# Reciprocals, two differences and a normalisation change engines in a four-layer kernel

## The chip, the cores and the metric

The kernel runs on one core of a Trainium2 chip, as one program of about 300,000 instructions. A core has five engines that run beside each other, each with its own list of instructions in a fixed order: TensorE (matrix products; PE in the rows, PEld for its weight loads), VectorE (DVE), ScalarE (ACT), GpSimd (POOL) and SyncE (SP), which here only issues DMAs. Engines wait for each other by semaphores. The time is what the device needs for one execution, in microseconds (us); lower is better. A number is the median of several runs.

## The reference

Four layers, each with a residual sum over a group-normalised input: window attention, a Fourier layer with a feed-forward part, a layer of gates and transfer functions, and a state-space scan. x is (2, 128, 128, 128) in f32. The change touches the third layer and the end of the fourth:

```python
# layer 3 of 4: T = 16 steps of a recurrence, per pixel and channel
forget_gate = sigmoid(x_ri @ Wf + bf + 2.0); input_gate = sigmoid(x_ri @ Wi + bi)
delta = softplus(x_ri @ Wd + bd) * 0.1
mag = sqrt(Ar ** 2 + Ai ** 2 + 1e-08)
scale = 0.95 * sigmoid(mag) / (mag + 1e-08)
Ar = Ar * scale; Ai = Ai * scale
def step(h_r, h_i):
    Ah_r = Ar * h_r - Ai * h_i
    Ah_i = Ar * h_i + Ai * h_r
    return fg_r * Ah_r + inp_r, fg_i * Ah_i + inp_i
# layer 4 of 4, behind the scan
y = (y - mean(y)) * rsqrt(var(y) + 1e-5) * ln_w + ln_b
y = y * silu(z)
out = x + y @ W_out.T
```

## The kernel before

The program is a row of seven stages, each a block of its own with a barrier behind it: first statistics, attention (`layer0`), Fourier layer (`layer1`), gates (`layer2`), convolution, scan, and `gate`. All data is f32, 128 partitions wide.

`layer2` computes the recurrence in closed form. Its loop has NP = 16 passes of 1024 pixels for both images' channel halves; a tile is 128x512, 128x1024 or 128x2048. `l2_orders` writes the order of the named steps by hand, for VectorE (v), ScalarE (a), TensorE (p) and GpSimd (g); a step of pass n may stand among those of pass n-1 or n+1. Each step signals its engine's semaphore once, so `V_(n, "sum")` is the count at which VectorE's step `sum` of pass n is done; `mine()` makes each VectorE step wait for the one before it. The steps that matter here:

- `m2`, `mag`, `sg`, `sc`, `Ar`, `Ai`: squared size, its root, the sigmoid of that, the scale, and the scaled A. Before the change the division by mag + 1e-8 is done on ScalarE: `lnm` takes a logarithm and `exm` the exponential of its negative, into `den`.
- `tau`, `A2`, `fp`, `del`, `D`: trace and determinant of a step's matrix, and D = 1 + del - tau. 1/D is done on ScalarE by `lnD` and `exD`, in `r`.
- `t2`, `t4`, `t8`, `t16` with `u4`, `u8`, `u16`: powers by squaring; ScalarE does the squares (`tau2`, `dd`, `d4`, `t2q`, `d8`, `t4q`, `t8q`).
- `PT`, `RQ`, `Mr`, `Mi`: p times the two parts of A (tiles q and rq), then the difference and the sum of their halves.
- `bef`, `Mf`, `ali`, `sum`: weights, products and the result; `ali` is the product of p and r, `sum` that of p and q. `st0` to `st3` are the statistics of the result for the next layer.
- GpSimd has `w` (softplus times input gate) and `ro` (the residual sum).

`gate` works in 64 blocks of 512 pixels with one list of (kind, block) for all engines. A kind lags behind the loads by a fixed number of blocks: the two halves of y are added on GpSimd (`ya`, L1919), their statistics taken on VectorE (`st`, `sq` once for eight blocks), y is normalised on ScalarE (`nr`, L1976), transposed on TensorE (`tp`) and scaled on ScalarE (L1968); z comes from TensorE and a silu on ScalarE (`zz`, L1987); GpSimd multiplies both (`zg`, L1915), TensorE applies W_out (`op`), VectorE adds x (`out`, L2001).

Of the kernel before, what the change touches and what calls it, by code (L numbers as in the profile page):

```python
# [9 lines left out]
ALU = mybir.AluOpType  # L10
ACT = mybir.ActivationFunctionType
# [805 lines left out]
def l2_orders(NP):  # L817
# [3 lines left out]
    v += [(k, 0) for k in "m2 sc Ar Ai".split()]  # L821
    for n in range(NP):
        nxt = n + 1 < NP
        v += [(k, n) for k in "p q fs tau A2 fp del D t2 bxr bxi u4 t4".split()]
        v += [("m2", n + 1)] * nxt
        v += [(k, n) for k in "inp u8 t8 PT RQ Mr Mi u16 t16 a b be y al bef Mf".split()]
        v += [(k, n + 1) for k in ("sc", "Ar", "Ai")] * nxt
        v += [("st%d" % k, n - 1) for k in range(4)] * (n > 0)
        v += [(k, n) for k in ("ali", "sum")]
# [3 lines left out]
    a += [(k, 0) for k in ["q", "mag", "lnm", "exm", "sg"] + gates + xn + ["Aq"]]  # L833
    for n in range(NP):
        nxt = n + 1 < NP
        a += [("q", n + 1)] * nxt
        a += [(k, n) for k in "tau2 dd d4 t2q d8 t4q".split()]
        a += [("mag", n + 1)] * nxt + [("lnD", n)] + [("lnm", n + 1)] * nxt
        a += [("exD", n)] + [("exm", n + 1)] * nxt + [("t8q", n)]
        a += [(k, n + 1) for k in ["sg"] + gates + xn + ["Aq"]] * nxt  # L840
# [3 lines left out]
    for n in range(NP):  # L844
        g += [("ro", n - 1)] * (n > 0)
        g += [("w", n + 1)] * (n + 1 < NP)
# [4 lines left out]
def layer2(nc, pool, ps, d, I, xin, xout):  # L851
# [10 lines left out]
    with ExitStack() as ctx:  # L862
# [3 lines left out]
        mvp, dm, tiny = ph.buf("mvp", 4, 2), ph.buf("dm", 4), ph.buf("tiny", 1)  # L866
# [7 lines left out]
        t4, t8 = fs, t2  # L874
# [6 lines left out]
        c_ld, w_ok, b_mm, b_ok, dve_s, act_s, pe_s, pool_s, mv_a, mv_mm, dm_ok, hm_ok = ph.sems(12)  # L881
# [9 lines left out]
        with nc.Block() as block:  # L891
# [87 lines left out]
            def _(e):  # L979
# [6 lines left out]
                for name, n in order_a:  # L986
# [8 lines left out]
                    elif name == "lnD":  # L995
                        act.wait_ge(dve_s, V_(n, "D"))
                        nc.scalar.activation(r, r, ACT.Ln).then_inc(act_s, 1)
                    elif name == "exD":
                        act.wait_ge(act_s, A_(n, "lnD"))
                        nc.scalar.activation(r, r, ACT.Exp, scale=-1.0).then_inc(act_s, 1)  # L1000
                    elif name == "lnm":
                        act.wait_ge(act_s, A_(n, "mag"))
                        act.wait_ge(dve_s, V_(n - 1, "Ai"))
                        nc.scalar.activation(den, m2, ACT.Ln, bias=tiny).then_inc(act_s, 1)
                    elif name == "exm":
                        act.wait_ge(act_s, A_(n, "lnm"))
                        nc.scalar.activation(den, den, ACT.Exp, scale=-1.0).then_inc(act_s, 1)
# [52 lines left out]
            def _(e):  # L1060
# [5 lines left out]
                for name, n in order_g:  # L1066
                    i = n % 2
                    if name == "w":
                        pl.wait_ge(act_s, A_(n, "s3"))
                        pl.wait_ge(dve_s, V_(n, "sc"))  # L1070
                        tt(flat(sp[i]), flat(sp[i]), ALU.mult, flat(g))
                    elif name == "ro":
                        pl.wait_ge(dve_s, V_(n, "sum"))
                        pl.wait_ge(res_ld[i], 64 * (n // 2 + 1))
                        tt(flat(out), flat(out), ALU.add, res[i].rearrange("p a b c -> p (a b c)"))

            @block.vector
            def _(e):
# [23 lines left out]
                nc.vector.memset(tiny, 1e-8)  # L1102
# [15 lines left out]
                for name, n in order_v:  # L1118
                    i = n % 2
                    if name == "m2":  # L1120
                        v.wait_ge(act_s, A_(n, "q"))
                        stt(m2, qa[:, 0, :], 1e-8, qa[:, 1, :], T, T)
                    elif name == "sc":
                        v.wait_ge(act_s, A_(n, "sg"))
# [52 lines left out]
                    elif name == "Mr":  # L1177
                        tt(q[:, 0, :], q[:, 0, :], S, rq[:, 1, :])
                    elif name == "Mi":
                        tt(q[:, 1, :], q[:, 1, :], T, rq[:, 0, :])  # L1180
# [7 lines left out]
                    elif name == "be":  # L1188
                        v.wait_ge(act_s, A_(n, "exD"))
# [5 lines left out]
                    elif name == "bef":  # L1195
                        stt(rq, f[i], 0.5, two(be), M, M)
# [663 lines left out]
def gate(nc, pool, ps, d, I, xin, xout):  # L1860
# [12 lines left out]
    with ExitStack() as ctx:  # L1873
# [9 lines left out]
        with nc.Block() as block:  # L1883
# [72 lines left out]
            def _(e):  # L1956
# [5 lines left out]
                for kind, n in order:  # L1962
# [7 lines left out]
                    elif kind == "nr":  # L1970
                        k, i = divmod(n, GR)
                        act.wait_ge(rc, 2 * k + 2)
                        y = yr[n % NY]
                        for a in range(4):
                            at = 4 * i + a
                            t = nc.scalar.activation(y[:, a, :], y[:, a, :], ACT.Identity, bias=mvr[k % 3][:, at, 0:1],  # L1976
                                                     scale=sdr[k % 3][:, at:at + 1])
                        t.then_inc(nrm, 1)
# [12 lines left out]
            def _(e):  # L1991
# [5 lines left out]
                for kind, n in order:  # L1997
                    if kind == "out":
                        v.wait_ge(op_mm, n + 1)
                        v.wait_ge(out_st[n % 3], 16 * (n // 3))  # L2000
                        nc.vector.tensor_tensor(outr[n % 3], xr[n % NX], op[n % 2], ALU.add).then_inc(o_dv, 1)  # L2001
                    elif kind == "st":
# [10 lines left out]
                    elif kind == "sq":  # L2013
# [4 lines left out]
                        v.wait_ge(rc, 2 * n + 1)  # L2018
                        m = mvr[n % 3][:, :, 0]
                        nc.vector.scalar_tensor_tensor(out=m, in0=m, scalar=-1.0, in1=sdr[n % 3], op0=ALU.mult,  # L2020
                                                       op1=ALU.mult).then_inc(rc, 1)
# [114 lines left out]
```

## Time and profile before

| | |
|---|---|
| median of 3 runs | 17436.13 us |
| runs | 17430.39 to 17439.26 us |
| the profiled execution | 17436.13 us, span 17434.3 us |
| PE, PEld | 14999.7 us (86%), 10888.3 us (62%) |
| DVE | 15172.8 us (87%) |
| ACT | 14292.4 us (82%) |
| POOL | 11441.1 us (66%) |
| DMA | 1801.57 MB, mean 103 GB/s |

The span runs from the first to the last instruction of one execution. The shares are busy time over the whole span; the scan alone takes the time from about 5.7 to 17.07 ms. Where the two touched stages lie is seen from their lines in time: `layer2` from about 4230 to 5140 us, `gate` from about 17080 us to the end.

### The profile page before, as it was taken

The page shows a single profiled execution, that of the slowest core. Times are in us where ns is not written, and L with a number is a line of the kernel's source. Part 1 is how long each engine was busy: PE and PEld are TensorE (multiplying, and loading weights), DVE is VectorE, ACT ScalarE, POOL GpSimd, SP SyncE. Part 2 cuts the span into 40 slices and gives each one's busy share as a digit, 9 for nine tenths or more (in the row PEclk, how much of TensorE's full clock was granted, in tenths as well). Part 3 has the DMA queues.
Part 4 walks back from the last instruction along what each step waited for, and adds up shares of the span by engine and source line. Part 5 has one row for each costly group of instructions (what it writes and reads, how often), then busy time and mean ns, then how long its engine had stood idle before and what let it go on. Part 6 is the DMA issues. An engine that isn't in the chain of part 4 may idle for free. (4 is left out here: it accounts for less than half of the span.)

```text
span 17434.3 us, 303249 instructions
## 1 busy us (share of the span) xinstructions
PE 14999.7 (86%) x109786; PEld 10888.3 (62%) x109786; DVE 15172.8 (87%) x19332; ACT 14292.4 (82%) x28231; POOL 11441.1 (66%) x7881
## 2 busy tenths in 40 slices
PE   8999999997349788888888888888888888888888
PEld 5666666673113566666676676666666666666664
DVE  6777777347989899999999999999999999999995
ACT  5666666334545899999999999999999999999998
POOL 1111111000110799999999999999999999999998
PEclk9999999888679999999999999999999999999999
DMA  1000000112224333333333433333333333334336
GB/s 64 12 16 16 12 16 12 62 38 64 68 59 160 138 122 122 116 120 120 124 133 134 134 131 127 133 125 122 122 118 120 120 126 131 134 134 133 128 125 243
DMA packets 810527, 1801.57 MB, mean 103 GB/s; under 512 B 201328, under 2 KB 432208, under 8 KB 803280
## 3 DMA queue, kind: packets, MB, share of 16 engines
q1 hardware_dynamic: 809040, 1782.17, 30.4%
q8 instruction: 881, 14.43, 0.3%
q14 instruction: 606, 4.96, 0.1%
HBM read 1505.11 MB, written 276.82 MB: 102 GB/s over the span
## 5 line engine op out<-in xcount | busy, mean ns | idle before, releaser
L1832 DVE TENSOR_TENSOR_SCAN sc_h<-ps,sc_dBu 128x512 f32<-128x512 f32 x8192 | 9441.6, 1203 | 419.1 <-ACT ps L1699 396.4
L1803 POOL TENSOR_TENSOR sc_dBu<-sc_du,sc_Bb 128x2048 f32<-128x2048 f32 x2048 | 9310.9, 4546 | 9.0 <-DMA sc_Bb<-BD 7.6
L1699 ACT ACTIVATE ps<-sc_de,sc_A 128x512 f32<-128x512 f32 x8192 | 5920.5, 772 | 205.9 <-DVE sc_h L1832 195.6
L1666 PE MATMUL ps<-base,sc_h 128*128 128x128 f32 x32768 | 4637.4, 281 | 1493.9 <-DVE sc_h L1832 645.9
L1764 ACT ACTIVATE sc_hs<-ps,sc_CT 128x256 f32<-128x256 f32 x12288 | 5176.7, 553 | 154.9 <-PE ps L1666 115.3
L1666 PEld LDWEIGHTS ps<-base,sc_h 128*128 128x128 f32 x32768 | 3585.2, 142 | 2576.6 <-DVE sc_h L1832 2242.3
L1678 PE MATMUL ps<-base,sc_hs 128*128 128x128 f32 x32768 | 4344.7, 276 | 0.9 <-ACT sc_Yd L1771 0.4
L1678 PEld LDWEIGHTS ps<-base,sc_hs 128*128 128x128 f32 x32768 | 3704.4, 142 | 602.9 <-issue 496.2
L449 DVE CUSTOM_DVE_ANT_0 l_T<-ps,l_rel 128x512 f32<-128x512 f32 x2048 | 1329.0, 686 | 840.8 <-PE ps L357 840.8
L302 POOL TENSOR_SCALAR l_nm<-l_mx 128x1 f32<-128x1 f32 x1024 | 270.7, 279 | 2531.7 <-DVE l_mx L449 2531.7
L416 ACT ACTIVATE l_P<-l_T,l_nm 128x1024 f32<-128x1024 f32 x1024 | 1176.8, 1149 | 319.4 <-POOL l_nm L302 319.4
L366 PEld LDWEIGHTS ps<-base,l_P 128*128 128x128 f32 x8192 | 880.5, 141 | 828.4 <-issue 720.8
L1844 DVE TENSOR_TENSOR sc_hs<-ps,sc_CT 128x512 f32<-128x512 f32 x2048 | 1342.7, 665 | 1.9 <-PE ps L1666 0.5
L1064 POOL TENSOR_TENSOR l_sp<-l_sp,l_g 128x2048 f32<-128x2048 f32 x16 | 72.4, 4527 | 1780.1 <-ACT l_sp L1026 1161.4
L366 PE MATMUL ps<-base,l_P 128*128 128x128 f32 x8192 | 1135.4, 281 | 37.4 <-DVE l_PT L457 36.2
L357 PE MATMUL ps<-l_k,l_q 32*128 32x512 f32 x4096 | 1161.6, 644 | 0.8 <-DVE l_mx L449 0.7
L421 ACT COPY l_PT<-ps 128x512 f32<-128x512 f32 x1024 | 594.7, 581 | 383.2 <-PE ps L366 383.2
L1797 POOL TENSOR_TENSOR sc_state<-sc_h,sc_E 128x4 f32<-128x4 f32 x2045 | 421.9, 206 | 489.9 <-DVE sc_h L1832 472.7
L457 DVE COPY l_PT<-ps 128x512 f32<-128x512 f32 x1024 | 702.3, 686 | 8.7 <-PE ps L366 8.7
L1786 POOL TENSOR_TENSOR sc_du<-sc_de,sc_u 128x2048 f32<-128x2048 f32 x128 | 582.4, 4550 | 170.6 <-ACT sc_de L1739 170.2
L1811 POOL TENSOR_TENSOR sc_dBu<-sc_dBu,sc_state 128x4 f32<-128x4 f32 x1984 | 398.1, 201 | 288.5 <-DVE sc_h L1832 3.0
L1643 PE MATMUL ps<-sc_X,sc_dtw 8*128 8x512 f32 x1024 | 577.8, 644 | 4.8 <-ACT sc_tmp L1732 2.7
(252 smaller groups left out, 14651.6 us busy)
## 6 DMA issues: line engine op xcount, KB each, us to landing
sc_Bb<-BD SPq DMA_DIRECT2D x2048, 512.0 KB, 6.2
sc_u<-U SPq DMA_DIRECT2D x256, 512.0 KB, 4.6
Y<-sc_Yt SPq DMA_DIRECT2D x256, 512.0 KB, 3.3
U<-cv_u SPq DMA_DIRECT2D x32, 2048.0 KB, 13.1
sc_Yt<-Y SPq DMA_DIRECT2D x128, 512.0 KB, 8.6
gt_y<-Y SPq DMA_DIRECT2D x128, 512.0 KB, 8.6
l_raw<-in_x SPq DMA_DIRECT2D x72, 288.0 KB, 4.3
st_x<-in_x SPq DMA_DIRECT2D x8, 2048.0 KB, 15.6
```

What stands on the lines that cost most here:

```text
L357: t = nc.tensor.matmul(p[:, i, :].rearrange("p (a b) -> p a b", a=2), Qb[qo % NO][hp, wj, :], kp[hp, :, wj * 128:wj * 128 + 256], start=Tr ...
L366: t = nc.tensor.transpose(PTp[g4][:, g * 128:(g + 1) * 128], Pb[x % 4][:, c:c + 128], d["ident"])
L416: nc.scalar.activation(Pb[x % 4], Tb[x % 4], ACT.Exp, bias=nm[:, p % 4, x % 2:x % 2 + 1], scale=-1.0, accum_out=rsum[Q % 4][:, x % 4:x % 4 ...
L449: t = nc.vector.tensor_tensor_reduce(Tb[(2 * x + i) % 4][:, 512 * o:512 * o + 512], slot[no % 2][:, i, :], rel[:, Q % 2, h, 512 * o:512 * ...
L457: nc.vector.tensor_copy(PT[x % 8][:, 4:8, :].rearrange("p a b -> p (a b)"), PTp[1]).then_inc(pt_d, 1)
L1666: t = nc.tensor.transpose(hT[g][:, j, h * 128:(h + 1) * 128], h_[:, h, k * 128:(k + 1) * 128], d["ident"])
L1678: t = nc.tensor.matmul(y[h][:, k * 128:(k + 1) * 128], hs[x % 3][:, k, h * 128:(h + 1) * 128], d["ident"], start=(m == 0 and k == 0), stop ...
L1699: nc.scalar.activation(dA[q % 3], de[n % 2][:, h, s0 * SL:(s0 + 1) * SL], ACT.Exp, scale=par[pno(n) % 2][3][:, h, m:m + 1]).then_inc(ex_do ...
L1764: t = nc.scalar.mul(hs[x % 3][:, k, :], hT[g][:, k % 2, :], ct[:, 4 * s0 + k, 8 + m:9 + m])
L1803: nc.gpsimd.tensor_tensor(dBu[x % 3], du[n % 2][:, :, s0 * SL:(s0 + 1) * SL].unsqueeze(1).broadcast_to([128, 2, 2, SL]), Bb[x % NBB].unsqu ...
L1832: nc.vector.tensor_tensor_scan(hr[P % 3][:, x % 2, h, ::step], dA[(2 * x + h) % 3][:, ::step], dBu[P % 3][:, x % 2, h, ::step], 0.0, ALU.m ...
L1844: nc.vector.tensor_tensor(hs[x % 3][:, 2 * g:2 * g + 2, :], hT[g], c, ALU.mult).then_inc(ev_v, 1)
```

## The change

In `layer2` the four ScalarE steps that formed reciprocals by logarithm and exponential go. VectorE forms `den` = m2 + 1e-8 with one scalar addition and inverts it (`ra`), and inverts D (`rD`), each with its reciprocal instruction. `Mr` and `Mi` go from VectorE to GpSimd, ahead of `w` of the next pass. `D` and `st0` to `st3` stand at other places of VectorE's list, and `w` waits for `D` of the pass before instead of its own `sc`. In `gate` the normalisation `nr` goes from ScalarE to VectorE, as four scalar instructions (subtract the mean, multiply by the inverse deviation) in place of four activations; the small product that formed the negative scaled mean goes.

```diff
@@ l2_orders
-    v += [(k, 0) for k in "m2 sc Ar Ai".split()]
+    trans = "den ra sc Ar Ai".split()
+    v += [(k, 0) for k in ["m2"] + trans]
-        v += [(k, n) for k in "p q fs tau A2 fp del D t2 bxr bxi u4 t4".split()]
+        v += [(k, n) for k in "p q fs tau A2 fp del t2 bxr bxi u4 t4".split()]
         v += [("m2", n + 1)] * nxt
-        v += [(k, n) for k in "inp u8 t8 PT RQ Mr Mi u16 t16 a b be y al bef Mf".split()]
+        v += [(k, n) for k in "inp u8 t8 PT RQ".split()]
+        v += [(k, n + 1) for k in ("den", "ra")] * nxt
+        v += [("st%d" % k, n - 1) for k in range(4)] * (n > 0)
+        v += [(k, n) for k in "u16 D rD t16 a b be y al bef Mf".split()]
         v += [(k, n + 1) for k in ("sc", "Ar", "Ai")] * nxt
-        v += [("st%d" % k, n - 1) for k in range(4)] * (n > 0)
...
-    a += [(k, 0) for k in ["q", "mag", "lnm", "exm", "sg"] + gates + xn + ["Aq"]]
+    a += [(k, 0) for k in ["q", "mag", "sg"] + gates + xn + ["Aq"]]
...
-        a += [("mag", n + 1)] * nxt + [("lnD", n)] + [("lnm", n + 1)] * nxt
-        a += [("exD", n)] + [("exm", n + 1)] * nxt + [("t8q", n)]
-        a += [(k, n + 1) for k in ["sg"] + gates + xn + ["Aq"]] * nxt
+        a += [(k, n + 1) for k in ["mag", "sg"] + gates[0:4]] * nxt
+        a += [("t8q", n)]
+        a += [(k, n + 1) for k in gates[4:] + xn + ["Aq"]] * nxt
...
         g += [("ro", n - 1)] * (n > 0)
+        g += [(k, n) for k in ("Mr", "Mi")]
         g += [("w", n + 1)] * (n + 1 < NP)
@@ layer2, GpSimd
                     if name == "w":
                         pl.wait_ge(act_s, A_(n, "s3"))
-                        pl.wait_ge(dve_s, V_(n, "sc"))
+                        pl.wait_ge(dve_s, V_(n - 1, "D"))
                         tt(flat(sp[i]), flat(sp[i]), ALU.mult, flat(g))
+                    elif name == "Mr":
+                        pl.wait_ge(dve_s, V_(n, "RQ"))
+                        tt(q[:, 0, :], q[:, 0, :], ALU.subtract, rq[:, 1, :])
+                    elif name == "Mi":
+                        tt(q[:, 1, :], q[:, 1, :], ALU.add, rq[:, 0, :])
@@ layer2, VectorE
+                    elif name == "den":
+                        v.wait_ge(act_s, A_(n, "sg"))
+                        mine()
+                        nc.vector.tensor_scalar(den, m2, 1e-8, None, T).then_inc(dve_s, 1)
+                    elif name == "ra":
+                        mine()
+                        nc.vector.reciprocal(den, den).then_inc(dve_s, 1)
...
+                    elif name == "rD":
+                        mine()
+                        nc.vector.reciprocal(r, r).then_inc(dve_s, 1)
...
                     elif name == "bef":
+                        v.wait_ge(pool_s, G_(n, "Mi"))
                         stt(rq, f[i], 0.5, two(be), M, M)
@@ gate, ScalarE
-                    elif kind == "nr":
-                        k, i = divmod(n, GR)
-                        act.wait_ge(rc, 2 * k + 2)
-                        y = yr[n % NY]
-                        for a in range(4):
-                            at = 4 * i + a
-                            t = nc.scalar.activation(y[:, a, :], y[:, a, :], ACT.Identity, bias=mvr[k % 3][:, at, 0:1],
-                                                     scale=sdr[k % 3][:, at:at + 1])
-                        t.then_inc(nrm, 1)
@@ gate, VectorE
+                    elif kind == "nr":
+                        k, i = divmod(n, GR)
+                        v.wait_ge(rc, k + 1)
+                        y = yr[n % NY]
+                        for a in range(4):
+                            at = 4 * i + a
+                            t = nc.vector.tensor_scalar(y[:, a, :], y[:, a, :], mvr[k % 3][:, at, 0:1],
+                                                        sdr[k % 3][:, at:at + 1], ALU.subtract, ALU.mult)
+                        t.then_inc(nrm, 1)
...
-                        v.wait_ge(rc, 2 * n + 1)
-                        m = mvr[n % 3][:, :, 0]
-                        nc.vector.scalar_tensor_tensor(out=m, in0=m, scalar=-1.0, in1=sdr[n % 3], op0=ALU.mult,
-                                                       op1=ALU.mult).then_inc(rc, 1)
```

VectorE in `layer2`, from the second of the products PT and RQ to the weights, before the change. l_rq<-l_p,l_A is RQ, l_q<-l_q,l_rq 128x1024 x2 are Mr and Mi, l_u is u16, l_fp is t16:

```order
L1090 TENSOR_TENSOR l_rq<-l_p,l_A 128x2048
L1090 TENSOR_TENSOR l_q<-l_q,l_rq 128x1024 x2
L1090 TENSOR_TENSOR l_u<-l_u,l_t 128x1024
L1094 SCALAR_TENSOR_TENSOR l_fp<-l_d,l_sq 128x1024
L1094 SCALAR_TENSOR_TENSOR l_be<-l_tau,l_u 128x1024
```

The same place after it; l_den<-l_m is den, the two reciprocals are ra and rD, l_r<-l_del,l_tau is D:

```order
L1086 TENSOR_TENSOR l_rq<-l_p,l_A 128x2048
L1121 TENSOR_SCALAR l_den<-l_m 128x512
L1124 RECIPROCAL l_den<-l_den 128x512
L1208 BN_STATS base<-l_out 128x6 x4
L1086 TENSOR_TENSOR l_u<-l_u,l_t 128x1024
L1090 SCALAR_TENSOR_TENSOR l_r<-l_del,l_tau 128x1024
L1180 RECIPROCAL l_r<-l_r 128x1024
L1090 SCALAR_TENSOR_TENSOR l_fp<-l_d,l_sq 128x1024
L1090 SCALAR_TENSOR_TENSOR l_be<-l_tau,l_u 128x1024
```

Two instructions went from this place to GpSimd, three new ones and five moved ones came. GpSimd's list for a pass in the middle after the change (before it, it holds only the first and the last row, by turns):

```order
L1055 TENSOR_TENSOR l_out<-l_out,l_res 128x2048
L1055 TENSOR_TENSOR l_q<-l_q,l_rq 128x1024 x2
L1055 TENSOR_TENSOR l_sp<-l_sp,l_g 128x2048
```

VectorE in `gate`, one block in the middle, after the change; before it the same rows stand there without that of gt_y<-gt_y,gt_mv,gt_sd, which was an activation on ScalarE:

```order
L1992 TENSOR_TENSOR gt_o<-gt_x,ps 128x512
L1999 TENSOR_SCALAR gt_y<-gt_y,gt_mv,gt_sd 128x256 x4
L2007 BN_STATS gt_bs<-gt_y 128x6 x4
L2011 BN_AGGR gt_mv<-gt_bs 128x2 x4
```

The four normalising instructions stand between the output sum of an older block and the statistics of a younger one.

## Rows read from the trace of the kernel before

**Rows 1.** Busy time by stretch: start:end, length, busy us of each engine (instructions), clock, DMA.
```profile
4647.50:4702.20 54.70, 19.50 (x60) 5.23 (x58) 52.64 (x39) 30.36 (x36) 9.05 (x2) 0.63 0.26 69
...
17200.00:17240.00 40.00, 37.97 (x135) 18.59 (x134) 21.59 (x84) 39.94 (x71) 40.00 (x18) 1.00 0.98 356
```
**Rows 2.** GpSimd's product in the gate: its line (ns min/median/max, first and last start), two rows.
```profile
L1915 POOL TENSOR_TENSOR gt_z<-gt_z,gt_g x64: 2347/2361/2386, 17122.7 to 17426.1; 128x1024 f32<-128x1024 f32 x64
...
17205.61 2.36 POOL L1915 TENSOR_TENSOR gt_z<-gt_z,gt_g 128x1024 f32<-128x1024 f32 x1
...
17210.24 2.36 POOL L1915 TENSOR_TENSOR gt_z<-gt_z,gt_g 128x1024 f32<-128x1024 f32 x1
```
**Rows 3.** Third layer in order of time, one pass: start us, us, engine, line, instruction.
```profile
4608.55 2.29 DVE L1090 TENSOR_TENSOR l_rq<-l_p,l_A 128x2048 f32<-128x2048 f32 x1
...
4610.88 2.48 DVE L1090 TENSOR_TENSOR l_q<-l_q,l_rq 128x1024 f32<-128x1024 f32 x2
...
4613.39 1.23 DVE L1090 TENSOR_TENSOR l_u<-l_u,l_t 128x1024 f32<-128x1024 f32 x1
...
4627.00 0.69 DVE L1094 SCALAR_TENSOR_TENSOR l_den<-l_sg,l_den 128x512 f32<-128x512 f32 x1
...
4627.84 4.53 POOL L1064 TENSOR_TENSOR l_sp<-l_sp,l_g 128x2048 f32<-128x2048 f32 x1 [41.02 <-DVE l_den L1094]
```
**Rows 4.** Scalar instructions of VectorE over SBUF, by line, and one pair in time.
```profile
L741 DVE TENSOR_SCALAR l_xn<-l_xn,base x8: 1330/1338/1347, 3115.4 to 3609.7; 128x2048 f32<-128x2048 f32 x8
...
L1995 DVE TENSOR_SCALAR gt_wzs<-gt_wz,base x2: 345/348/352, 17083.0 to 17083.2; 128x256 f32<-128x256 f32 x2
...
17082.96 0.61 DVE L1995 TENSOR_SCALAR gt_wzs<-gt_wz,base 128x256 f32<-128x256 f32 x2 [7.52 <-DMA gt_lnp<-in_lnp]
```
**Rows 5.** VectorE's reciprocals: one line, and a group (busy us, mean ns).
```profile
L797 DVE RECIPROCAL l_f<-l_f x64: 3333/3341/3343, 3426.5 to 4212.7; 128x512 f32<-128x512 f32 x64
...
L2017 DVE RECIPROCAL gt_sd<-gt_sd 128x32 f32<-128x32 f32 x8 | 2.8, 353 | 27.6 <-ACT gt_sd L1981 27.6
```
**Rows 6.** Third layer, tile p: the products with r, and the sums with q.
```profile
L1090 DVE TENSOR_TENSOR l_p<-l_p,l_r x16: 2291/2359/5331, 4301.1 to 5122.2; 128x2048 f32<-128x2048 f32 x16
L1090 DVE TENSOR_TENSOR l_out<-l_p,l_q x16: 2291/2293/2294, 4306.4 to 5124.6; 128x2048 f32<-128x2048 f32 x16
```
**Rows 7.** GpSimd in order of time, the second w.
```profile
4299.74 4.51 POOL L1064 TENSOR_TENSOR l_sp<-l_sp,l_g 128x2048 f32<-128x2048 f32 x1 [43.72 <-DVE l_den L1094]
```
**Rows 8.** Third layer in order of time, the start of the first pass.
```profile
4236.74 1.28 ACT L1004 ACT_TABLE_LOAD   x1
...
4240.72 1.28 ACT L1011 ACT_TABLE_LOAD   x1
...
4254.23 2.29 DVE L1090 TENSOR_TENSOR l_p<-l_xn,ps 128x2048 f32<-128x2048 f32 x1 [9.43 <-ACT l_xn L1032]
```
**Rows 9.** Third layer in order of time, the square of tau, and del.
```profile
4591.29 1.05 ACT L983 ACTIVATE l_sq<-l_tau 128x1024 f32<-128x1024 f32 x1
4591.56 1.22 DVE L1090 TENSOR_TENSOR l_del<-l_fp,l_A 128x1024 f32<-128x1024 f32 x1
```
**Rows 10.** Gate in order of time: VectorE's statistics and output sum of one block.
```profile
17210.31 1.41 DVE L2007 BATCH_NORM_STATS2 gt_bs<-gt_y 128x6 f32<-128x256 f32 x4 [2.25 <-POOL gt_y L1919]
...
17212.05 0.65 DVE L2001 TENSOR_TENSOR gt_o<-gt_x,ps 128x512 f32<-128x512 f32 x1
```
**Rows 11.** Gate, L2015: its line, then two of its eight instructions and GpSimd's beside them.
```profile
L2015 DVE TENSOR_SCALAR gt_sd<-gt_mv x8: 464/481/7404, 17110.8 to 17377.2; 128x32 f32<-128x32 f32 x8
...
17141.30 2.36 POOL L1915 TENSOR_TENSOR gt_z<-gt_z,gt_g 128x1024 f32<-128x1024 f32 x1
...
17143.22 0.48 DVE L2015 TENSOR_SCALAR gt_sd<-gt_mv 128x32 f32<-128x32 f32 x1
...
17258.49 7.40 DVE L2015 TENSOR_SCALAR gt_sd<-gt_mv 128x32 f32<-128x32 f32 x1
...
17263.50 2.35 POOL L1919 TENSOR_TENSOR gt_y<-gt_y 128x1024 f32<-128x1024 f32 x1
```

More of the change, by code:

```diff
@@ L865, in layer2 @@
         WGs, bgb, pk, hm = ph.buf("wgs", 2, 3, 128), ph.buf("bgb", 6, 2), ph.buf("pk", 2, 2, 2), ph.buf("hm", 128)
-        mvp, dm, tiny = ph.buf("mvp", 4, 2), ph.buf("dm", 4), ph.buf("tiny", 1)
+        mvp, dm = ph.buf("mvp", 4, 2), ph.buf("dm", 4)
         xc, res, bas = ph.bufs(2, "xc", 2, 2 * N), ph.bufs(2, "res", 2, 2, N), ph.bufs(2, "bas", 2 * N)
@@ L880, in layer2 @@
         bank = [ps[:, i, :] for i in range(8)]
-        c_ld, w_ok, b_mm, b_ok, dve_s, act_s, pe_s, pool_s, mv_a, mv_mm, dm_ok, hm_ok = ph.sems(12)
+        c_ld, w_ok, b_mm, b_ok, eps_ok, dve_s, act_s, pe_s, pool_s, mv_a, mv_mm, dm_ok, hm_ok = ph.sems(13)
         xc_ld, res_ld, bas_ld = ph.sems(2), ph.sems(2), ph.sems(2)
@@ L994, in _ @@
                         nc.scalar.activation(m2, m2, ACT.Sqrt).then_inc(act_s, 1)
[L995 to L1007, printed above, removed]
                     elif name == "sg":
@@ L1101, in _ @@
                 nc.vector.tensor_scalar(bg[:, 0:2], bg[:, 0:2], 2.0, None, T)
-                nc.vector.memset(tiny, 1e-8)
                 nc.vector.tensor_copy(nk[0:64, 0, :], kern[0:64, 2, :])
@@ L1122, in _ @@
                         stt(m2, qa[:, 0, :], 1e-8, qa[:, 1, :], T, T)
+                    elif name == "den":
[5 more added lines that the diff above has]
+                        nc.vector.reciprocal(den, den).then_inc(dve_s, 1)
                     elif name == "sc":
-                        v.wait_ge(act_s, A_(n, "sg"))
                         stt(den, sg, 0.95, den, M, M)
@@ L1176, in _ @@
                         stt(r, de, 1.0, tau, T, S)
[L1177 to L1180, printed above, removed]
+                    elif name == "rD":
+                        mine()
+                        nc.vector.reciprocal(r, r).then_inc(dve_s, 1)
                     elif name == "t16":
@@ L1188, in _ @@
                     elif name == "be":
-                        v.wait_ge(act_s, A_(n, "exD"))
                         stt(be, be, 2.0, r, T, M)
```

## The prediction, made before the changed kernel ran

> **What bounds the kernel now.** I read the page first, then a table of busy time by stretch, then the groups of instructions by line, then single rows in order of time. The change touches two of the seven stages: the third layer, sixteen passes of one loop from 4235 us on, and the last stage, the gate, the final 350 us. The page's busy shares are averages over all seven, so the two have to be read alone. In one pass of the third layer's loop, 54.7 us long, VectorE is busy 52.64 us, ScalarE 30.36 and GpSimd 9.05 [rows 1]. The 2.06 us left over are gaps of some 0.04 us behind each VectorE instruction. So VectorE alone sets the pass, and what is put on it or taken from it there counts in full, 16 times. In 40 us of the gate [rows 1] ScalarE is busy 39.94, GpSimd 40.00, TensorE 37.97 us, and the DMA share is 0.98, while VectorE is busy 21.59. Four resources are full there at once; VectorE has room. GpSimd takes 4.63 us from one product (L1915) to the next, with one sum between and no gap (17205.61 to 17210.24, rows 2). Over the stage its 64 products start from 17122.7 to 17426.1 us [rows 2]: 303.4 / 63 = 4.82 us a block.
>
> **Third layer, time added to VectorE and taken off it.** The two differences Mr and Mi leave VectorE. The pair starts at 4610.88 and what follows at 4613.39 [rows 3]: minus 2.51 us a pass. The new den is a scalar addition over 128x512. The trace has no such row; between 0.348 us for 256 columns and 1.338 for 2048 [rows 4] the line gives 0.49, with a gap of 0.04 (4608.55 + 2.29 to 4610.88, rows 3) 0.53. The new ra is a reciprocal over 128x512, which the trace has: 3.341 us [rows 5], 3.38 with its gap. The new rD is one over 128x1024: from 0.353 us at 32 columns and 3.341 at 512 [rows 5] a column costs 6.23 ns, so 6.53 us, 6.57 with its gap. D and the four statistics instructions only change place.
>
> The Trainium skill (VectorE: DVE Perf Modes, "First, the fixed hardware budget") says that a reciprocal is an iterated division with a repeat count of 8. Taken as eight cycles an element at the 0.96 GHz of its tables, as an estimate, rD would be 8.5 us and ra 4.3, and the sum below some 45 us larger. The 6.23 ns a column of the rows say less, and the rows decide.
>
> One stall goes. The product of p and r (both in SBUF) has a median of 2.359 us and a longest of 5.331, where its like, the sum of p and q, has 2.293 [rows 6]. The longest is the first, from 4301.1: GpSimd works from 4299.74 for 4.51 us [rows 7], and 4304.25 plus 2.29 is 6.5, where it ends. GpSimd's w, the cause, now starts behind D and lies beside the one-input reciprocal rD (4.53 against 6.53 us). (5.33 - 2.29 + 15 x 0.07) / 16 = 0.25 us a pass.
>
> On the first pass den and ra cost nothing: VectorE idles 9.43 us before p, until ScalarE's xn is there [rows 8], and ScalarE's way to it is shorter by two table loads, a logarithm and an exponential, from 4236.74 to 4240.72 [rows 8]: minus 3.98 us once. The sum: 16 x (6.57 - 2.51 - 0.25) = 61.0, and 15 x (0.53 + 3.38) = 58.7, minus 4.0: **plus 115.7 us**. Covers: D stood between del and t2, which needs ScalarE's square of tau; that ends at 4592.34, and del at 4592.78 [rows 9], so nothing is late. If that square came 1 us later, it would cost 0.6 us a pass. Mr and Mi take GpSimd 2 x 2.36 us (its 128x1024 row, rows 2), and VectorE needs them only after den, ra, four statistics, rD and eight instructions of 1.23, some 23 us. den waits for sg: behind t4 ScalarE has one square of 1.05 [rows 9], two loads of 1.28 [rows 8] and two functions over half the columns, under 6 us, while VectorE comes to den 10 us behind t4 (0.69 + 3 x 2.29 + 2 x 1.23). The other table loads that ScalarE drops lie under VectorE's 52.64 us and give nothing.
>
> **What den may cost more.** den can start when RQ has ended, and so can Mr on GpSimd. VectorE follows itself after 0.04 us; GpSimd's w starts 0.15 us behind its releaser (4627.00 + 0.69 to 4627.84, rows 3). I take it that den comes first. If it doesn't, it waits for Mr or for both, 2.3 to 4.7 us on 15 passes: 35 to 70 us. Less than 0.49 I exclude, since den has no row to shorten.
>
> **Gate.** ScalarE gives up four normalising instructions a block (L1976), VectorE the eight small products (L2020), and VectorE gets four scalar instructions over 128x256. Their like is L1995: 0.348 us alone, 0.61 for two in a row [rows 4], so 0.26 from start to start and 1.13 for four. VectorE's other work is 1.74 us a block for statistics (17210.31 to 17212.05) and 0.65 for the output sum [rows 10]. By busy time alone VectorE would stay at 3.5 us, and the block would fall from 4.82 to GpSimd's 4.63 us, minus 10 us over the 54 blocks in which both GpSimd instructions and the normalisation are in flight.
>
> But a scalar instruction over SBUF shares something with GpSimd. L2015 is one, over 32 columns, and should take less than the 0.35 us of 256. Its eight rows have a median of 0.481 us and a longest of 7.404 [rows 11]. From 17143.22 it lasts until 17143.70, where GpSimd's product has just ended at 17143.66 [rows 11]: it was held to the end of that. From 17258.49 it lasts 7.40 us, through the rest of one GpSimd instruction and all of three more, and ends as GpSimd goes idle at 17265.85 [rows 11]. Six times of the eight GpSimd had its next instruction ready: four times L2015 got in between, twice it didn't. Reciprocals show no holding (L2017, 0.353 us, rows 5).
>
> So four such instructions a block meet an engine that is busy without a break. The bounds: if the four go through together, GpSimd and they are serial, 4.63 + 1.13 = 5.76 us a block, plus 0.94 x 54 = 51 us. If GpSimd gets in between them, and each of its two instructions a block falls on a waiting normalisation, VectorE's stream is the block: 1.13 + 1.74 + 0.65 + 4.63 = 8.15 us, plus 3.33 x 54 = 180 us. If one of the two falls beside statistics and output sum, it is 8.15 - 2.31 = 5.84. Because the rows show the two engines taking turns in four of six cases, I expect a mixture of the last two, and take the middle, 7.0 us: 2.15 x 54 = **plus 116 us**. The last ten blocks have one GpSimd instruction each, and room. Minus 10 is the end on the other side, without any holding.
>
> The Trainium skill (SBUF — State Buffer, "Who interferes with whom") says that a tensor_scalar in a two-port mode and a GpSimd instruction take one port pair as an exclusive lock, and that whoever issues first has it while the other blocks. By it alone no normalisation waits for more than the GpSimd instruction in flight, and the block stays at or below 8.15 us. The rows of 7.40 us show waits through later issued ones as well, so it can come out worse than by the rule.
>
> **The sum.** The profiled execution took 17436.1 us, 17434.3 of span and 1.8 around it; it is the median of the three runs. 17436.1 + 115.7 + 116 = **17668 us**.
>
> **The rivals.** First, the four normalisations keep GpSimd out until all are done: 17436.1 + 115.7 + 51 = 17603. For it: there is no wait between them, and they overlap by 0.09 us. Against it: GpSimd would already be waiting, as L2015 was when it got in.
>
> Second, the normalisations take no part in that sharing, so the change's wait doesn't occur: 17436.1 + 115.7 - 10 = 17542. For it: L2015 reads every second element, they read dense rows. Against it: dense rows of this kind (L741) run at 0.65 ns a column where two-input rows need 1.12 [rows 4, 6], as if by a second way in, which L2015's holding also suggests.
>
> Third, den loses its race on every pass, or GpSimd holds VectorE off in the gate as in the rows of 7.40 us: 17668 + 35 to 100 = 17703 to 17768.
>
> Fourth, not slower: the price of a reciprocal. If over these operands it ran near the 1.2 ns a column of the other rows, ra would be 0.69 and rD 1.23 us, and a pass would change by 0.53 + 0.73 + 1.27 - 2.51 - 0.25 = -0.23 us; with 4 us from the first pass and 10 from the gate the kernel would take 17418. It decides at about 1.4 ns a column. Against it: the 64 rows of L797 lie between 3.333 and 3.343 us [rows 5], 6.5 ns a column.
>
> **How the numbers follow.** The forecast has 0.45, the first rival 0.2, the second 0.12, the third 0.2, the fourth 0.03. The likeliest is 17668. The range goes from the second rival, 17540, to 17770, and leaves out the fourth and the worst of the third. About 0.2%, 35 us, is what a measurement of this kernel can tell from no change. All cases but the fourth are slower by over 100 us: slower 0.96, same 0.03, faster 0.01.
>
> **What would show it.** In the changed profile: a pass of the third layer of 54.7 + 8.0 - 0.3 = 62.4 us; two reciprocal groups of 3.34 and 6.53 us, x16; the product of p and r at 2.29; den at 0.49 (race won) or above 2.8 (lost). In the gate: normalising rows well above 0.35 us in the mean, near 7 us from one L1915 product to the next, GpSimd busy for two thirds and ScalarE for less than half of a stretch that they fill now. The prediction is wrong if the passes stay near 55 us, if the gate's block falls to 4.6 us, or if the normalising rows are 0.35 us long beside a full GpSimd.

## The result, and the profile after

| | before | after |
|---|---|---|
| median | 17437.69 us | 17710.15 us |
| runs | 17430.39 to 17439.49 us (4) | 17700.98 to 17712.85 us (4) |
| ratio after / before | | 1.0156, 95% interval 1.0139 to 1.0174 |
| span of the profiled execution | 17434.3 us | 17712.7 us |

The kernel became 1.6% slower, 272.5 us by the medians. The forecast was 17668 us, plus 232 (slower by more than 0.2%), its range 17540 to 17770. The two spans differ by 278.4 us, and all that follows is read between them, stage by stage. A stage is best cut at a row that both traces have:

| stretch | before | after | difference |
|---|---|---|---|
| start to the first m2 of the third layer | 4235.4 us | 4236.3 us | +0.9 |
| from there to the start of the third layer's last sum | 889.2 | 1039.2 | +150.0 |
| from there to the gate's first GpSimd sum | 11962.5 | 11962.1 | -0.4 |
| from there to the end | 347.2 | 475.1 | +127.9 |

Both touched stages grew, and the 12 ms between them, convolution and scan, did not move. The layers ahead of the third took some 35 us less in some executions, whatever the kernel, so what is compared below is mostly a stage within a trace. The forecast had +115.7 for the first and +116 for the second.

**Third layer.** Its lines in the profile after (duration in ns as minimum/median/maximum, then first and last start) answer to [rows 5, 6]:

```profile
L1121 DVE TENSOR_SCALAR l_den<-l_m x16: 427/2611/2620, 4239.7 to 5183.1; 128x512 f32<-128x512 f32 x16
L1124 DVE RECIPROCAL l_den<-l_den x16: 3352/3353/3354, 4240.1 to 5185.8; 128x512 f32<-128x512 f32 x16
...
L1180 DVE RECIPROCAL l_r<-l_r x16: 6552/6553/6553, 4287.1 to 5254.2; 128x1024 f32<-128x1024 f32 x16
...
L1086 DVE TENSOR_TENSOR l_p<-l_p,l_r x16: 2291/2291/2292, 4308.2 to 5273.1; 128x2048 f32<-128x2048 f32 x16
L1086 DVE TENSOR_TENSOR l_out<-l_p,l_q x16: 2291/2292/2293, 4310.5 to 5275.5; 128x2048 f32<-128x2048 f32 x16
```

The two reciprocals stand within 0.03 us of their forecasts, 3.34 and 6.53. The product of p and r never takes more than 2.292 us, where it had a median of 2.359 and a longest of 5.331 [rows 6]: that stall is gone. One line stands out, den: 0.43 us once, on the first pass, and 2.61 otherwise. The last line gives the pass: (5275.5 - 4310.5) / 15 = 64.33 us, where the sums of [rows 6] give (5124.6 - 4306.4) / 15 = 54.55.

What den meets is seen in order of time (start, duration, engine, line; the row of before is the l_rq row of [rows 3]):

```profile
4661.91 2.29 DVE L1086 TENSOR_TENSOR l_rq<-l_p,l_A 128x2048 f32<-128x2048 f32 x1
4664.29 4.86 POOL L1055 TENSOR_TENSOR l_q<-l_q,l_rq 128x1024 f32<-128x1024 f32 x2 [22.85 <-DVE l_rq L1086]
4664.31 2.61 DVE L1121 TENSOR_SCALAR l_den<-l_m 128x512 f32<-128x512 f32 x1
4666.96 3.35 DVE L1124 RECIPROCAL l_den<-l_den 128x512 f32<-128x512 f32 x1
...
4675.85 6.55 DVE L1180 RECIPROCAL l_r<-l_r 128x1024 f32<-128x1024 f32 x1
4675.96 4.50 POOL L1055 TENSOR_TENSOR l_sp<-l_sp,l_g 128x2048 f32<-128x2048 f32 x1 [6.81 <-DVE l_r L1090]
```

RQ ends at 4664.20. Mr starts on GpSimd 0.09 us later, den on VectorE 0.11 us later, so Mr is first by 0.02 us. den then lasts until 4666.92, a little behind the first half of Mr and Mi's 4.86 us. The reciprocal behind it lies beside Mi for over 2 us and takes its usual 3.35; rD lies beside w and takes its usual 6.55. So a scalar addition is held while GpSimd works, and a reciprocal isn't.

**Gate.** Two stretches after, to be laid beside [rows 1] (start:end, length, then busy us of PE, PEld, DVE, ACT, POOL with counts, clock, DMA share, GB/s); the first is a little over one pass of the third layer, the second the middle of the gate:

```profile
4650.00:4712.00 62.00, 19.13 (x60) 5.53 (x62) 59.97 (x38) 21.79 (x28) 13.88 (x4) 0.59 0.17 46
...
17310.00:17630.00 320.00, 228.40 (x689) 115.36 (x688) 316.47 (x572) 134.85 (x191) 206.61 (x86) 0.88 0.64 212
```

In the gate VectorE is busy 316.47 us of 320, where it had 21.59 of 40. ScalarE is down to 42%, GpSimd to 65%, TensorE to 71%, the DMA share to 0.64. There are 86 GpSimd instructions, 43 blocks: 320 / 43 = 7.4 us each. The lines of the gate, which answer to [rows 2, 4]:

```profile
L1999 DVE TENSOR_SCALAR gt_y<-gt_y,gt_mv,gt_sd x256: 380/409/2508, 17266.7 to 17694.8; 128x256 f32<-128x256 f32 x128
...
L1915 POOL TENSOR_TENSOR gt_z<-gt_z,gt_g x64: 2343/2452/2565, 17274.2 to 17703.8; 128x1024 f32<-128x1024 f32 x64
...
L1919 POOL TENSOR_TENSOR gt_y<-gt_y x64: 2338/2386/2595, 17237.6 to 17646.5; 128x1024 f32<-128x1024 f32 x64
```

The first of them once more as a group, with its busy time in us and its mean in ns:

```profile
L1999 DVE TENSOR_SCALAR gt_y<-gt_y,gt_mv,gt_sd 128x256 f32<-128x256 f32 x256 | 293.4, 1207 | 0.0
```

The median of the 256 normalising instructions is 0.409 us and hides what happens; the mean is 1.207. They are 293.4 us of VectorE's time. Over the whole stage a block takes (17703.8 - 17274.2) / 63 = 6.82 us, after 4.82 before [rows 2].

Single blocks in order of time, VectorE's rows and GpSimd's:

```profile
17502.56 1.39 DVE L2007 BATCH_NORM_STATS2 gt_bs<-gt_y 128x6 f32<-128x256 f32 x4
...
17502.45 2.41 POOL L1919 TENSOR_TENSOR gt_y<-gt_y 128x1024 f32<-128x1024 f32 x1
...
17504.85 1.38 DVE L1999 TENSOR_SCALAR gt_y<-gt_y,gt_mv,gt_sd 128x256 f32<-128x256 f32 x4
...
17506.38 2.36 POOL L1915 TENSOR_TENSOR gt_z<-gt_z,gt_g 128x1024 f32<-128x1024 f32 x1 [1.52 <-ACT gt_g L1968]
...
17508.44 7.50 DVE L1999 TENSOR_SCALAR gt_y<-gt_y,gt_mv,gt_sd 128x256 f32<-128x256 f32 x4
17508.69 2.41 POOL L1919 TENSOR_TENSOR gt_y<-gt_y 128x1024 f32<-128x1024 f32 x1
17511.05 2.40 POOL L1915 TENSOR_TENSOR gt_z<-gt_z,gt_g 128x1024 f32<-128x1024 f32 x1
17513.42 2.38 POOL L1919 TENSOR_TENSOR gt_y<-gt_y 128x1024 f32<-128x1024 f32 x1
17515.87 1.39 DVE L2007 BATCH_NORM_STATS2 gt_bs<-gt_y 128x6 f32<-128x256 f32 x4
```

The same four instructions take 1.38 us where GpSimd is idle (17504.86 to 17506.38), and then 7.50 us beside three GpSimd instructions. The second, third and fourth of those that take 7.50, one by one:

```profile
17508.81 2.44 DVE L1999 TENSOR_SCALAR gt_y<-gt_y,gt_mv,gt_sd 128x256 f32<-128x256 f32 x1
17511.17 2.43 DVE L1999 TENSOR_SCALAR gt_y<-gt_y,gt_mv,gt_sd 128x256 f32<-128x256 f32 x1
17513.53 2.42 DVE L1999 TENSOR_SCALAR gt_y<-gt_y,gt_mv,gt_sd 128x256 f32<-128x256 f32 x1
```

Each starts 0.11 to 0.12 us behind a GpSimd instruction (17508.69, 17511.05, 17513.42) and ends 0.15 us behind that instruction's end: each waits for one, the one in flight, and none for two. So it is throughout: 104 of the 256 take longer than 0.6 us, each beside one GpSimd instruction, and the longest takes 2.508. From 17504.85 to 17508.44, 3.59 us, is a whole turn of VectorE with nothing held. Over the 64 blocks the four last about 1.4 us in 9, 1.7 in one, 3.4 to 3.8 in 13, about 5.4 in 36 and 7.5 to 8.4 in 5. From 1.38 to 5.43 are two steps of 2.03 us, one hold each by one GpSimd instruction. Statistics, aggregation and output sum take 17504.85 - 17502.56 = 2.29 us, and the four instructions overlap the next statistics by some 0.08. With two held the turn is 2.29 + 5.43 - 0.08 = 7.64 us, and 7.4 is that with shorter and longer ones mixed in.

### The profile page after: what moved, and what is told of

Its sections match the earlier page's. It is cut to its first block and busy times, and to the rows that moved or that the text cites. A ratio compares the mean times of both kernels' runs of the same rounds, so it can differ in the third digit from the quotient of the medians.

```text
span 17712.7 us, 303205 instructions
## 1 busy us (share of the span) xinstructions
PE 15026.3 (85%) x109786; PEld 10892.6 (61%) x109786; DVE 15589.3 (88%) x19595; ACT 14073.8 (79%) x27877; POOL 11538.5 (65%) x7913
```

## The experiments

The kernel before took 17434.76 to 17438.23 us beside these runs.

**The third layer's part alone.** The gate is that of the kernel before.

The edit against the changed kernel, at the instruction it turns on:

```diff
@@ gate
-                            t = nc.vector.tensor_scalar(y[:, a, :], y[:, a, :], mvr[k % 3][:, at, 0:1],
-                                                        sdr[k % 3][:, at:at + 1], ALU.subtract, ALU.mult)
+                            t = nc.scalar.activation(y[:, a, :], y[:, a, :], ACT.Identity, bias=mvr[k % 3][:, at, 0:1],
+                                                     scale=sdr[k % 3][:, at:at + 1])
...
```

> The third layer is the changed one, the gate stage is that of before. Theory: the third layer costs 151 us (its last sum starts at 5275.5 us in the changed trace against 5124.6) and the gate stage the other 128; the two do not touch each other. So 17437 + 151 = 17588 us, and the gate's product starts 4.82 us apart as before. Rival: the longer third layer changes nothing by itself and the gate's loss grows or shrinks with it (DMA state, clock): then the two halves do not add up to 278 and this run is off 17588 by more than 30 us.

Measured: 17584.95 us, ratio 1.0078 (1.0061 to 1.0095), that is 146.7 us over its own before. The block of its gate is 4.87 us, near the old 4.82.

**The gate's part alone.** The counterpart: the third layer is that of the kernel before.

Against the changed kernel, at its core:

```diff
@@ l2_orders
-        v += [(k, n) for k in "inp u8 t8 PT RQ".split()]
-        v += [(k, n + 1) for k in ("den", "ra")] * nxt
-        v += [("st%d" % k, n - 1) for k in range(4)] * (n > 0)
-        v += [(k, n) for k in "u16 D rD t16 a b be y al bef Mf".split()]
+        v += [(k, n) for k in "inp u8 t8 PT RQ Mr Mi u16 t16 a b be y al bef Mf".split()]
...
```

> The third layer is that of before, the gate stage the changed one. Theory: 17437 + 128 = 17565 us, product starts 6.8 us apart, normalising rows near 1.2 us in the mean with 0.38 as the shortest. Rival as for the other half: a sum of the halves other than 278 us.

Measured: 17553.81 us, ratio 1.0067 (1.0052 to 1.0082), plus 115.6 us. Its block is (17538.0 - 17115.2) / 63 = 6.71 us. The two halves give 146.7 + 115.6 = 262 of the 272 us; the gate's stage is 467.0 us here, 8 less than in the whole change. So they hardly touch each other, and each may be explained by itself.

**den ahead of the products.** Everything of the change stays, but den stands two steps earlier, where GpSimd has nothing to do.

```diff
-        v += [(k, n) for k in "inp u8 t8 PT RQ".split()]
-        v += [(k, n + 1) for k in ("den", "ra")] * nxt
+        v += [(k, n) for k in "inp u8 t8".split()]
+        v += [("den", n + 1)] * nxt
+        v += [(k, n) for k in "PT RQ".split()]
+        v += [("ra", n + 1)] * nxt
```

> As the changed kernel, but den of the next pass stands ahead of PT and RQ, when GpSimd has nothing to do. Theory (den is held by the difference Mr, one GpSimd instruction long): den 0.43 us in all 16 passes instead of 2.61, a pass of 62.3 us instead of 64.5, 17710 - 15 x 2.18 = 17677 us. Rival (den is slow for itself, or Mr then takes the time from ra or the statistics): den stays at 2.6 or the next instructions grow, and the pass stays at 64.5 us.

Measured: 17675.93 us, ratio 1.0136 (1.0121 to 1.0151), 34 us less than after. Its two rows (ns minimum/median/maximum):

```profile
L1123 DVE TENSOR_SCALAR l_den<-l_m x16: 426/426/428, 4237.2 to 5146.5; 128x512 f32<-128x512 f32 x16
L1126 DVE RECIPROCAL l_den<-l_den x16: 3352/3353/3353, 4237.6 to 5151.6; 128x512 f32<-128x512 f32 x16
```

den is 0.43 us on all sixteen passes and the pass is (5241.4 - 4307.0) / 15 = 62.29 us. From the first m2 to the last sum the layer takes 1007.6 us, 118.4 over the kernel before. The forecast's sum for this layer without a lost race was 115.7. den's 2.61 us were a matter of its neighbour, not of its own work.

**Only the wait moved.** The order stays that of after, with den right behind RQ; the wait for ScalarE's sg, which den needs, is made earlier, ahead of PT. den then has one semaphore to wait for instead of two.

```diff
                     elif name == "PT":
+                        if n + 1 < NP:
+                            v.wait_ge(act_s, A_(n + 1, "sg"))
```

> As the changed kernel, same order, but VectorE takes the wait for sg one step earlier, ahead of PT, so den has one wait in place of two. In the changed trace den starts 0.11 us behind RQ and Mr 0.09 us. Theory (the race is decided by who starts first): den starts 0.04 us behind RQ, wins, takes 0.43 us; 15 x 2.18 = 33 us less in the third layer. Rival (GpSimd wins whatever the start): den stays at 2.6 us.

Measured in one run: den 0.427 us in the median, pass (5209.0 - 4274.6) / 15 = 62.29 us, the layer 1008.2 us. (The total, 17641.56 us, holds a third layer that began 35 us earlier than in the changed kernel, and isn't used.) Its rows in order of time:

```profile
4615.13 2.29 DVE L1086 TENSOR_TENSOR l_rq<-l_p,l_A 128x2048 f32<-128x2048 f32 x1
4617.46 0.43 DVE L1121 TENSOR_SCALAR l_den<-l_m 128x512 f32<-128x512 f32 x1
4617.92 3.35 DVE L1124 RECIPROCAL l_den<-l_den 128x512 f32<-128x512 f32 x1
...
4617.50 4.92 POOL L1055 TENSOR_TENSOR l_q<-l_q,l_rq 128x1024 f32<-128x1024 f32 x2 [22.91 <-DVE l_rq L1086]
```

den starts 0.04 us behind RQ's end at 4617.42, Mr 0.08 us behind it. In the changed kernel it was 0.11 and 0.09. The second semaphore wait in front of den costs VectorE 0.07 us and loses the race by 0.02 us. That makes den 2.18 us longer and the pass 2.04 (64.33 - 62.29), 31 us in all (1039.2 - 1008.2). No instruction and no order was changed for it.

**Mr and Mi back on VectorE.** The change without its move of the two differences.

```diff
-        v += [(k, n) for k in "inp u8 t8 PT RQ".split()]
+        v += [(k, n) for k in "inp u8 t8 PT RQ Mr Mi".split()]
...
-        g += [(k, n) for k in ("Mr", "Mi")]
```

> As the changed kernel, but Mr and Mi are VectorE's again, behind RQ, and GpSimd has only w and ro. Theory: VectorE gets 2.51 us a pass more and den loses its hold of 2.18, so the pass is 64.5 + 0.33 = 64.8 us, 5 us more over the layer: moving the two differences was worth almost nothing, since den's hold took it back. Rival (the move was worth its 2.51 us): pass of 67.0 us, 40 us more.

Measured in one run: 17704.52 us; den 0.428 us in the median; pass (5270.2 - 4300.9) / 15 = 64.62 us, against 64.33 after. The move to GpSimd took 2.51 us a pass off VectorE and brought 2.18 back as den's hold: 0.3 us a pass was left of it.

**GpSimd taken out of the gate.** The third layer is as after. GpSimd's two instructions a block work on one column of each row only, so the second half of y isn't added and most of the product with the gate is left out. Their number, their waits and all other engines' work stay.

```diff
-nc.gpsimd.tensor_tensor(zr[n % 5], zr[n % 5], gr[n % 3], ALU.mult)
+nc.gpsimd.tensor_tensor(zr[n % 5][:, :, 0:1], zr[n % 5][:, :, 0:1], gr[n % 3][:, :, 0:1], ALU.mult)
...
-nc.gpsimd.tensor_tensor(yr[n % NY], yr[n % NY], y2r[n % 4], ALU.add)
+nc.gpsimd.tensor_tensor(yr[n % NY][:, :, 0:1], yr[n % NY][:, :, 0:1], y2r[n % 4][:, :, 0:1], ALU.add)
```

> As the changed kernel, but GpSimd's two instructions per gate block work on one column in place of 1024, so y's second half is not added and most of the gate product is left out. Theory (the normalising instructions are held by GpSimd's long ones): they fall from 1.2 us to about 0.4 in the mean, and the block from 6.8 us to about 4.4, set by TensorE (4.37) and the DMAs; about 150 us less than the changed kernel. Rival (VectorE is slow with these instructions whatever GpSimd does, or the chain through TensorE and ScalarE sets the block): they stay near 1.2 us, or the block stays above 6.

Measured in one run: from the first GpSimd sum to the end 307.3 us in place of 475.1, a block (17508.7 - 17241.2) / 63 = 4.25 us. Its normalising line:

```profile
L1999 DVE TENSOR_SCALAR gt_y<-gt_y,gt_mv,gt_sd x256: 380/407/412, 17232.9 to 17499.6; 128x256 f32<-128x256 f32 x128
```

Four of them in order of time:

```profile
17322.03 1.38 DVE L1999 TENSOR_SCALAR gt_y<-gt_y,gt_mv,gt_sd 128x256 f32<-128x256 f32 x4
```

And a stretch of its gate, busy time by engine in the columns of before:

```profile
17300.00:17340.00 40.00, 40.00 (x153) 22.01 (x151) 34.46 (x125) 28.11 (x42) 3.97 (x19) 1.00 1.02 364
```

The longest of 256 is now 0.412 us where it was 2.508, and four take 1.38. VectorE executes the same list (34.46 of 40) and no longer fills the stretch: TensorE (40.00) and the DMA (a share of 1.02) do. So the held time is GpSimd's doing, all of it. Four instructions cost 1.38 us of VectorE by themselves, of which 64 blocks make 88 us out of the 293.4; the other 205 are holding.

**One, then two of the four on VectorE.** From the kernel before; of a block's four normalising instructions the last one (two) goes to VectorE, with a semaphore of its own, the others stay on ScalarE. It is written as a product and a sum, since the negative scaled mean is there. The diff is for one; for two it is range(2, 4).

```diff
+                    elif kind == "nr":
+                        v.wait_ge(rc, 2 * k + 2)
+                        for a in range(3, 4):
...
+                            t = nc.vector.tensor_scalar(y[:, a, :], y[:, a, :], sdr[k % 3][:, at:at + 1],
+                                                        mvr[k % 3][:, at, 0:1], ALU.mult, ALU.add)
+                        t.then_inc(nrv, 1)
```

> The kernel before, with one of the four normalising instructions of a block on VectorE (y times the inverse deviation plus the ready scaled mean) and three on ScalarE. Theory (holding by the instruction in flight, turn by turn): one instruction is held for up to 2.3 us a block, VectorE has room for that (2.4 of 4.8 us used), and the block is GpSimd's two instructions plus 0.3 for the shared way, 4.9 to 5.0 us: at most 10 us slower than before. Rival (ScalarE is what bounds the stage before): the block falls to 4.63 us, 12 us faster.

> As the run with one, but two of the four on VectorE. Theory: up to two held per block (2 x 2.35 + 0.8 + 2.4 of VectorE = 7.9 at worst, 5.5 if they share one hold), block 5.2 to 6.0 us, 25 to 75 us slower than before; with four it was 6.8. Rival: no growth with the number of instructions, block as with one.

Measured in one run each. One: 17433.55 us beside 17434.76, block (17423.6 - 17127.9) / 63 = 4.69 us. Two: 17471.08 us, block (17461.1 - 17130.0) / 63 = 5.26 us. For one, the theory behind the expectation missed: it wanted a slower block, and the gate came out 7.7 us shorter (339.5 against 347.2). The rows say how. The line of the kernel with one:

```profile
L2009 DVE TENSOR_SCALAR gt_y<-gt_y,gt_sd,gt_mv x64: 402/2468/2487, 17122.7 to 17413.5; 128x256 f32<-128x256 f32 x64
```

Four of its rows in order of time:

```profile
17204.60 2.37 POOL L1915 TENSOR_TENSOR gt_z<-gt_z,gt_g 128x1024 f32<-128x1024 f32 x1
17204.63 2.48 DVE L2009 TENSOR_SCALAR gt_y<-gt_y,gt_sd,gt_mv 128x256 f32<-128x256 f32 x1
17206.91 2.41 POOL L1919 TENSOR_TENSOR gt_y<-gt_y 128x1024 f32<-128x1024 f32 x1
...
17209.29 2.36 POOL L1915 TENSOR_TENSOR gt_z<-gt_z,gt_g 128x1024 f32<-128x1024 f32 x1
```

And a stretch of its gate, by engine:

```profile
17200.00:17240.00 40.00, 38.65 (x144) 20.64 (x143) 37.90 (x89) 38.48 (x66) 40.00 (x18) 1.00 0.97 344
```

The instruction is held for a whole GpSimd instruction in 37 of the 64 blocks (median 2.468 us), and it costs nothing: VectorE's turn is 2.29 + 2.48 - 0.08 = 4.69 us, and GpSimd's two take 4.69 from product to product (17204.60 to 17209.29), against 4.63 before [rows 2]. VectorE's room of [rows 1] was just used up. ScalarE, freed of a quarter of its normalising, is at 38.48 of 40. With two, first the line:

```profile
L2009 DVE TENSOR_SCALAR gt_y<-gt_y,gt_sd,gt_mv x128: 397/806/2555, 17124.7 to 17451.4; 128x256 f32<-128x256 f32 x128
```

Then three pairs in order of time:

```profile
17205.40 4.81 DVE L2009 TENSOR_SCALAR gt_y<-gt_y,gt_sd,gt_mv 128x256 f32<-128x256 f32 x2
...
17212.43 2.77 DVE L2009 TENSOR_SCALAR gt_y<-gt_y,gt_sd,gt_mv 128x256 f32<-128x256 f32 x2
...
17217.41 2.77 DVE L2009 TENSOR_SCALAR gt_y<-gt_y,gt_sd,gt_mv 128x256 f32<-128x256 f32 x2
```

Two instructions in a row mostly last 2.77 us, the length of one hold; the turn is 2.29 + 2.77 - 0.08 = 4.98 us (17212.43 to 17217.41), where nothing else comes in. In the steady part every eighth turn, which holds the work on the deviations as well, takes 6.7 to 8.0 us, and single pairs last up to 4.83, as the first; both raise the mean to 5.26. Four are mostly held twice (5.43). None, one, two and four instructions on VectorE thus make blocks of 4.82, 4.69, 5.26 and, with the gate changed alone, 6.71 us.

**The one-instruction version, timed.** The kernel with one of the four on VectorE once more, with the edit above, in eleven runs.

> The kernel before with one of the four normalising instructions of a block on VectorE, again, now timed. In the one look its gate stage was 7.7 us shorter than before (339.5 against 347.2 us from the first GpSimd sum to the end; 4.69 us a block against 4.82). Theory (ScalarE, not GpSimd, set part of the blocks): the shorter stage comes again, 17437 - 8 = 17429 us, 0.04% faster, which rounds of this kind can barely tell from nothing. Rival (it was chance of that execution): 4.8 us a block and 17437 us.

Measured: 17428.54 us beside 17436.36, ratio 1.0000 (0.9991 to 1.0009). The gate of its trace was again 7.8 us shorter, 339.4 us, but 0.04% of the whole can't be told from no change. It beats the changed kernel, not measurably the one before. No version that is measurably faster than both was found.

## Why the prediction came out as it did

**What bounds each stage** held: VectorE in the third layer, all others but VectorE in the gate.

**The third layer's durations** held: ra 3.353 us (3.34 forecast), rD 6.553 (6.53), the product of p and r without its stall, den 0.43 where nothing holds it (0.49, below which the prediction had excluded it). The first pass gained what was said: from m2 to p it took 4254.23 - 4235.37 = 18.86 us [rows 8] and after 4251.22 - 4236.34 = 14.88, that is 3.98 less:

```profile
4236.34 0.69 DVE L1090 SCALAR_TENSOR_TENSOR l_m<-l_qa 128x512 f32<-128x512 f32 x1 [4.92 <-ACT l_qa L987]
...
4251.22 2.29 DVE L1086 TENSOR_TENSOR l_p<-l_xn,ps 128x2048 f32<-128x2048 f32 x1 [5.57 <-ACT l_xn L1023]
```

Where the race is mended, the pass is 62.29 us for the 62.4 forecast.

**"I take it that den comes first" failed.** It rested on two figures, 0.04 us from one VectorE instruction to the next and 0.15 us from a releaser to GpSimd's w [rows 3]. Both were the wrong rows for this place. Mr starts 0.08 to 0.09 us behind RQ, not 0.15. And den has two semaphores to wait for, sg and its predecessor, where most steps of VectorE have one; it starts 0.11 us behind RQ. The step's own price for the loss, 2.3 to 4.7 us on 15 passes, was a little too high at its lower end: 2.61 - 0.43 = 2.18 us, times 15 = 32.7. With it the layer's term is 115.7 + 32.7 = 148.4 of the measured 150.0.

**The gate's term, 116, was mis-sized and measured 127.9.** Its mechanism was right: VectorE, held by GpSimd, becomes the bound. Three sizes were off, in both directions. Four instructions alone take 1.38 us, not 1.13: an instruction with two per-partition operands takes 0.38 to 0.41 us where the one of [rows 4], with one, takes 0.348. Whether the second operand makes the difference was not tested. A hold costs 2.03 us, not 2.31, so that the turn with both held is 7.64 and not 8.15 us. And the two ends of the mixture were weighted equally (7.0), where 36 blocks of 64 had two holds and 5 more than two: 7.4 in the steady part. These errors partly cancel, and that 7.0 lies near the measured 7.16 below owes something to luck. The term's own last step has a slip: 7.0 - 4.82 is 2.18, not 2.15, and makes 118. By place: up to the last GpSimd sum (L1919, starting at 17372.9 before and 17646.5 after) 52 blocks took 250.2 us from the first product's start and now take 372.3, 7.16 us each, plus 122.1; the twelve products behind it took 53.2 us and take 57.3, plus 4.1; the ends of the stage add 1.7. So "the last ten blocks have ... room" held for most, not all of them: the first few are still 5.2 to 6.6 us apart, the last eight gaps 4.31.

By the Trainium skill (SBUF — State Buffer, "Who interferes with whom") whoever issues first has the shared port pair for the whole instruction, and the other waits. The rows agree, in the race of den and Mr to 0.02 us and in the gate: there each held instruction waits for the one GpSimd instruction that had started no later than it, and the 7.50 us are three such waits in a row. The longer waits that the prediction added to the rule, as in L2015's rows of 7.40 us, met none of the 256 normalising instructions (at most 2.508 us). That single blocks pass 8.15 us all the same comes from three or four GpSimd instructions beside the four, and in every eighth block from the work on the deviations.

**The rivals.** That the four keep GpSimd out (5.76 us a block) happened nowhere: in 9 blocks of 64 they went through together, but GpSimd stood idle there, waiting for ScalarE or a DMA until the last of the four ran, as from 17504.86 to 17506.38. No holding at all is excluded by the kernel without GpSimd's work. The third rival joined two things. Its first half, den losing its race, happened on 15 passes. Its second, an instruction held through several GpSimd ones, happened to no normalisation: in the 5 longest blocks three or four instructions waited, each for one. The first half alone makes 17668 + 33 = 17701 us, and the rest to the profiled 17714 is the gate's 12. So what came was half of a rival that had a chance of 0.2, and its price for the race was about right. A cheap reciprocal is excluded by the lines of L1124 and L1180. The 1.4 ns a column at which that rival was said to decide is where a pass gains nothing; with its 14 us from the first pass and the gate the kernel would have come out even at nearly 2, an estimate from the same prices.

**Left open.** Before the change L2015 was held for 7.40 us in two places, one instruction through several of GpSimd's, and let in at others [rows 11]; why it, and none of the normalising instructions, was not found. Nor was it worked out how many GpSimd instructions fall beside the four in a given block. Whether a normalisation written with one-input instructions of the kind that isn't held would pay was not tried.

## What to carry to other kernels

Before work is moved to an engine that has room, ask what that room lies beside: here 46% of VectorE's time lay idle [rows 1], one of four normalising instructions a block went there free, and all four made it the bound, since they waited for GpSimd. When an instruction of one engine and one of another wait for the same producer, count the waits in front of each; hundredths of a microsecond decide who goes first, and a wait moved up by one step may be the whole repair. A median hides holding: read the mean and the maximum beside it.

## What the runs showed of the hardware

- A VectorE scalar instruction over SBUF beside GpSimd lasts until a GpSimd instruction ends: 0.43 became 2.61 us (den), 0.40 became 2.47 (one normalising instruction). A reciprocal (3.35 and 6.55 us) and the statistics (1.39 us for four) kept their durations beside the same GpSimd instructions.
- In the gate after the change each held instruction waited for one GpSimd instruction and ended 0.15 us behind it; of four in a row, two GpSimd instructions held two (5.43 us), three held three (7.50), and of two in a row one was mostly held (2.77).
- A second semaphore wait in front of a VectorE instruction made it start 0.07 us later (0.11 against 0.04 us behind its predecessor).
- GpSimd pays too, but little: its product went from 2.361 to 2.452 us in the median.
- The reciprocal costs 6.553 / 1024 = 6.4 ns a column, five times the 1.2 ns of a two-input instruction over the same tile (1.23 us), and it is the same at 512 columns (6.5).
